# The load of the turned squares is issued by GpSimd, not by SyncE, in the attention of a macaron block

## The edit

The function `load_long` moves from SyncE's program to GpSimd's, with the same waits. SyncE called it between `store_sums(i-1)` and `spread_sums(i-1)`; GpSimd calls it at the head of step `i`, behind the wait for the first scores of step `i` and ahead of `join`, the fetches and the puts of that step (and behind all of those of step `i-1`). `dma_start` of GpSimd goes over GpSimd's own software queue. Buffers and sizes stay as they are.

```diff
--- before.py
+++ after.py
@@ -743,15 +743,6 @@
                 for g in range(P // BLOCK):
                     sp.dma_start(rows[g], turned[g * BLOCK:(g + 1) * BLOCK, :].rearrange("r (j e) -> r j e", e=EACH)).then_inc(turned_stored, 16)
 
-            def load_long(i):
-
-                sp.wait_ge(turned_stored, stored_long(i + 1))
-                if i == 0:
-                    for j in LATE_IN:
-                        sp.wait_ge(y_stored[j], stored(last_in_place(j, NTS[0])))
-                wait(sp, z_ps, i)
-                sp.dma_start(late_t, turned_dram[i % 2]).then_inc(late_loaded, 16)
-
             load_first_tiles()
             for n in range(RING[0], NTS[0]):
                 load_tile(0, n)
@@ -763,7 +754,6 @@
             for i in range(STEPS):
                 if i > 0:
                     store_sums(i - 1)
-                    load_long(i - 1)
                     spread_sums(i - 1)
                 if i < STEPS - 1:
                     store_long(i)
@@ -908,6 +898,15 @@
                 if number_put in UP_AHEAD_OF_PUT:
                     pool.wait_ge(up_ps, UP_AHEAD_OF_PUT[number_put])
 
+            def load_long(i):
+
+                pool.wait_ge(turned_stored, stored_long(i + 1))
+                if i == 0:
+                    for j in LATE_IN:
+                        pool.wait_ge(y_stored[j], stored(last_in_place(j, NTS[0])))
+                wait(pool, z_ps, i)
+                pool.dma_start(late_t, turned_dram[i % 2]).then_inc(late_loaded, 16)
+
             for u in range(U1):
                 pool.wait_ge(routed, u + 1)
                 for t in range(unit_tiles(u).stop - unit_tiles(u).start):
@@ -948,6 +947,8 @@
             for i in range(STEPS):
                 b, s = divmod(i, PAIRS)
                 pool.wait_ge(s_ps, S_USES * i + 1)
+                if i > 0:
+                    load_long(i - 1)
                 if i == 0:
                     join(1)
                 early = 2 if b == 0 else 0
```

## The program it belongs to

```python
x = L0_attn_x                                   # 8 x 512 x 128, float32
x = x + 0.5 * ffn(layernorm(x), Wr, br, W1, b1, W2, b2)
x = x + attn(layernorm(x), W_Q, W_K, W_V, W_O)  # 16 heads of 64
x = x + 0.5 * ffn(layernorm(x), Wr, br, W1, b1, W2, b2)

def attn(x, W_Q, W_K, W_V, W_O):
    q, k, v = (einsum('ahe,bce->bach', W, x) for W in (W_Q, W_K, W_V))
    scores = einsum('bach,baCh->bacC', k, q)
    masked = where(tril(ones((n, n))), scores, -1e10)
    attn = softmax(masked / sqrt(64), axis=-1)
    z = einsum('bacC,baCh->bach', attn, v)
    return einsum('aeh,bach->bce', W_O, z)

def ffn(x, Wr, br, W1, b1, W2, b2):             # 8 experts, the best 2 per token
    weights = softmax over the two highest of (x @ Wr + br)
    return sum over experts e of weights[e] * (relu(x @ W1[e] + b1[e]) @ W2[e] + b2[e])
```

## Where the time went without the edit

| what | before |
|---|---|
| median of three runs (lowest to highest) | 923.51 us (923.21 to 925.56) |
| the profiled execution, its time | 930.75 us |
| the profiled execution, its span | 929.0 us |
| busy: PE / DVE / ACT / POOL | 888.7 / 778.9 / 704.5 / 280.1 us |
| share of the chain that ended last: ACT / PE / DVE / issue / DMA | 30 / 26 / 21 / 11 / 8% |
| DMA queue of SyncE / of GpSimd, share of 16 engines | 51.3% (135.53 MB) / 7.4% (18.17 MB) |
| granted TensorE clock, mean | 0.99 |

### Its profile

The page is one execution under the profiler, slowest core; times in us unless marked ns, Lnnn a source line. Parts: engine busy times, 40 slices in busy tenths (PEclk is TensorE's granted clock), DMA queues, the critical chain, the costliest instruction groups (busy, mean ns, idle before and its releaser), DMA issues.

```text
span 929.0 us, 25311 instructions
## 1 busy us (share of the span) xinstructions
PE 888.7 (96%) x7882; PEld 780.6 (84%) x7882; DVE 778.9 (84%) x3083; ACT 704.5 (76%) x2040; POOL 280.1 (30%) x328
## 2 busy tenths in 40 slices
PE   7999999989999999999999999999999999999994
PEld 6889899868887878888888888888888787999994
DVE  7878788779799899899889889989989997785675
ACT  3787667587878787887888787888787877886980
POOL 4777203142120112222321312210200103667551
PEclk9999999999999999999999999999999999999998
DMA  9777556265566565655556565555554564556757
GB/s 235 233 221 242 174 155 200 65 149 141 159 159 185 134 201 149 180 148 168 156 162 164 155 170 146 174 144 171 140 169 137 169 160 153 159 160 198 217 162 215
DMA packets 141300, 157.43 MB, mean 169 GB/s; under 512 B 35328, under 2 KB 108832, under 8 KB 141168
## 3 DMA queue, kind: packets, MB, share of 16 engines
q1 hardware_dynamic: 128256, 135.53, 51.3%
q0 software_dynamic: 8352, 18.17, 7.4%
q10 hardware_dynamic: 4560, 2.12, 0.8%
HBM read 97.53 MB, written 58.23 MB: 168 GB/s over the span
## 4 chain that ended last, share of the span: by engine, by line
ACT 30%; PE 26%; DVE 21%; issue 11%; DMA 8%; POOL 2%; SPq 1%; DVEq 1%; POOLq 0%; ACTq 0%
ACT arena L1126 19%; PE psum L2380 9%; DVE arena L1955 7%; ACT arena L1136 5%; PE psum L2331 2%; PE psum L2333 2%; PE psum L2332 2%; ACT arena L1120 2%; ACT k_hi L1115 2%; POOL x_slots L852 2%; ACT q_hi L1111 2%; DVE arena L1970 2%; PE psum L2353 2%; DMA inv_dram<-inv_sum 2%; PE psum L2343 1%
## 5 line engine op out<-in xcount | busy, mean ns | idle before, releaser
L1126 ACT ACTIVATE arena<-arena,neg_max 128x512 f32<-128x512 f32 (+3 forms) x512 | 283.3, 568 | 109.6 <-DVE neg_max L1955 109.6
L1955 DVE CUSTOM_DVE_ANT_0 arena<-psum,causal 128x512 f32<-128x512 f32 (+3 forms) x512 | 213.9, 486 | 2.2 <-PE psum L2495 1.9
L1069 ACT ACTIVATE arena<-psum,b_t 128x256 f32<-128x256 f32 (+1 forms) x336 | 120.8, 443 | 37.0 <-PE psum L2333 27.4
L2380 PE MATMUL psum<-w_sb,arena 128*128 x1136 | 143.3, 278 | 0.2
L871 POOL DMA_INDIRECT arena<-y_tiles,y_at x64 | 60.8, 950 | 272.1 <-PE psum L2495 188.0
L2380 PEld LDWEIGHTS psum<-w_sb,arena 128*128 128x128 f32 x1136 | 136.7, 195 | 0.6 <-issue 0.6
L852 POOL DMA_INDIRECT x_slots<-xr,slot x64 | 62.0, 968 | 231.3 <-PE psum L2495 186.9
L1985 DVE TENSOR_TENSOR arena<-psum,arena 128x512 f32<-128x512 f32 x64 | 69.2, 1082 | 43.2 <-PE psum L2559 31.7
L1126 ACT ACTIVATION_READ_ACCUMULATOR arena<-arena,neg_max 128x1 f32 x512 | 104.6, 204 | 0.0
L1136 ACT ACTIVATE arena<-psum 128x512 f32<-128x512 f32 x192 | 99.1, 583 | 0.2 <-PE psum L2536 0.2
L2550 PE MATMUL psum<-arena 128*64 128x384 f32 (+2 forms) x768 | 97.0, 388 | 0.6 <-ACT arena L1136 0.6
(11 more groups left out here) (363 smaller groups left out, 2010.1 us busy)
## 6 DMA issues: line engine op xcount, KB each, us to landing
turned_dram<-arena SPq DMA_DIRECT2D x252, 128.0 KB
y_all<-turned_dram SPq DMA_DIRECT2D x63, 512.0 KB, 4.9
arena<-inv_dram SPq DMA_DIRECT2D x128, 128.0 KB, 3.4
w_raw<-in_L_ffn_W_dram SPq DMA_DIRECT2D x60, 256.0 KB
xg<-x_slots SPq DMA_DIRECT2D x43, 144.0 KB
arena<-in_L_ffn_W_dram SPq DMA_DIRECT2D x24, 256.0 KB
arena<-y_rows SPq DMA_DIRECT2D x16, 256.0 KB, 4.6
y_tiles<-y_all SPq DMA_DIRECT2D x27, 128.0 KB, 1.8
```

Source lines behind the costliest of these rows:

```text
L1069: ins = act.activation(h_t[side(f, n)][:, k, 0:rows], H_BANKS[side(f, n)][k // 2][:, k % 2 * rows:(k % 2 + 1) * rows], ACT.Relu, bias=b1_t ...
L1126: ins = act.activation(prob_tile(i, h, t), prob_tile(i, h, t), ACT.Exp, scale=-1.0, bias=neg_max[i % 2][:, h, t:t + 1], accum_out=row_sum[ ...
L1955: ins = dve.tensor_tensor_reduce(out=prob_tile(i, h, t), in0=score_tile(t, h), in1=causal[:, SEQ - (t + 1) * P:SEQ], scale=-1.0, scalar=-2 ...
L2380: ins = pe.matmul(Y_BANKS[side(f, n)][:, r * D:(r + 1) * D], h_t[side(f, n)][:, k, r * P:(r + 1) * P], w2_sb[:, bass.ds(e * (CHUNKS * D) + ...
```

## A guess before measuring

The prediction took a tight loop of ScalarE, VectorE and TensorE to bound attention in steady steps. Steady steps at 0, give or take 3 us, plus step 1's stall gave +7.5 to +8 us: 931.3 us, range 926 to 943.

## Timing with the edit

Slower: a run takes 0.98% more time than it did.

| | before | changed |
|---|---|---|
| median (lowest to highest), 10 runs each | 926.59 us (923.21 to 929.87) | 935.89 us (932.68 to 940.08) |
| ratio, 95% interval | | 1.0098 (1.0073 to 1.0124) |
| the profiled execution, its time / span | 930.75 / 929.0 us | 945.21 / 943.5 us |

The change makes the kernel about 9.1 us slower (0.0098 of 926.59). The profiled execution of the changed kernel is slower than every timed one, so its trace shows more of the trouble than a typical run has.

The account below looks back on a forecast made before the run.

Parts of the forecast that it names:

- The stall of step 1: Step 1: GpSimd issues the load only after its adds at 201.24 us; TensorE stands 8.5 us, nearly all reaching the end.
- 0.96 us for its issue: GpSimd's issue of the load: claimed to take 0.96 us instead of 0.41, delaying the landing in step 1 by 0.6 us.
- the 0.5 to 1 us that a wait for the sums was to hide: Step 1: about 0.5 to 1 us of TensorE's stall hidden by a wait for the spread sums in the same step.
- The steady steps: Steps after step 1: earlier but slower issue lands the data at about the same time; 0, give or take 3 us.
- The 0.8 us: A steady step: GpSimd can issue the load about 0.8 us before SyncE did, 201.41 against 202.25 us.
- The rival named beforehand: Later steps' slack absorbs step 1's stall, earlier issue removes waits; time near 919 us, chance of faster 0.07.
- 5.1 us of waits: Second half of attend: waited for the load 12 times in 63 steps, 5.1 us, about all an earlier load could return.

## Afterwards

### Why the prediction was right in its sum and wrong in its parts

The forecast was 931.3 us on a kernel before of 923.5, that is 7.8 us slower; the measured ratio of 1.0098 (1.0073 to 1.0124) is 9.1 us. The direction and the size hold, the size in part by luck: one part was put too high, the other at nothing, and the two errors made up for each other. Forecast were 7.5 to 8 us for step 1 and 0 for the rest; with the first load alone moved the kernel was 5.3 us slower. That leaves 3.8 us of the 9.1 for the other loads, and 7.0 on the chip of that run, where the changed kernel was slower by 1.32% (0.87 to 1.76), 12.3 us.

**The main cause is that the load has left an in-order queue that put it in the right place, and this costs twice.** Once it is GpSimd's order that is wrong: in step 1 the load stands behind the join of batch 1. With only this first load moved to GpSimd the kernel took 935.14 us against 930.15, 0.57% (0.39 to 0.76) more, some 5.3 us. And in all steps it is SyncE's order that is lost: sums' store, load, spread, stores. With the first load left on SyncE and the other 62 on GpSimd the kernel was 1.15% (0.73 to 1.57) slower; with the same 62 on GpSimd but the old order of the starts forced by waits it was, on another chip, 0.40% (0.22 to 0.59) slower.

**The stall of step 1: right in mechanism.** The prediction said that GpSimd would issue the load only after its two adds, at 201.2 us, that TensorE would stand 8.5 us, and that 7.5 to 8 us would reach the end. The trace shows the load behind the adds, a wait of 5.6 us, and 6.6 us more in steps 1 and 2. Four terms were off. The adds ended at 199.49 us and not at 201.24, for the fetched rows that they wait for had landed at 196.87 instead of 198.60; in the kernel before, the load of 512 KB was on its way beside those rows. (From the last fetch to the first add it is 5.2 us there and 3.8 us in the changed kernel; with only the first load put back on SyncE it is 5.3 us again.) The load landed 4.0 us after its issue and not 5.5; 0.96 us for its issue was the figure of an indirect transfer, and the plain one took 0.60. These two bring the landing 3.3 us forward. And one term was missing: after standing idle TensorE ran at a granted clock of 0.50 to 0.54, from 203 to 209 us, so the sixteen matmuls that need the load took 1.97 us instead of 1.09. So the stall is 2.9 us shorter than forecast (TensorE too came to its wait 0.4 us earlier), and the clock gives part of it back. Last, the 0.5 to 1 us that a wait for the sums was to hide are not seen: steps 1 and 2 grew by 1.0 us more than TensorE waited. The Trainium skill, "TensorE: Matmul & The Clock Gate", Part 1, describes such a gate, which sets the clock by how busy TensorE has been; the trace agrees, with 0.50 behind the wait and 1.00 again from 209 us.

**The steady steps: this step of the prediction failed.** It put them at "0, give or take 3 us in all", because GpSimd can issue 0.8 us earlier and its issue takes 0.5 us longer. Measured were 8.8 us more in steps 3 to 63 of one profile of the changed kernel and 10.4 in a second. The 0.8 us are not there: they were read at GpSimd's wait for the scores, but the load waits for the stores of the turned squares as well, and in steps 3 to 63 it started 0.56 us behind the sums' store, where SyncE had started it at 0.63. In the mean the landing was as forecast in the first profile: 5.5 us behind the start of the sums' store, and 5.6 in the kernel before (5.9 in the second profile, on another chip). But a mean says little where only the late steps are on the critical path. Two things happen in single steps:
- GpSimd ahead: in four steps of the second profile the load started 0.26 to 0.52 us ahead of the sums' store, whose 4 KB then landed after 4.5 to 5.3 us; in the same four steps of the kernel before it was 2.8 to 3.8. The spread of the sums starts as soon as they land, so VectorE's division is late; the four steps together grew by 2.8 us. With the load made to wait for the sums, all four went back to their old length. It does not cost each time: in one step the load was 0.92 us ahead and nothing was lost.
- GpSimd behind: where the stores of the turned squares land late, the spread overtakes the load. In the first profile of the changed kernel this is step 20: a store lands 5.8 us after its issue, the spread starts 0.11 us ahead of the load, TensorE waits 3.1 us, its granted clock is 0.50 behind that, and steps 20 and 21 are 5.1 us longer than before, more than half of the 8.8. The kernel before has such a late store in step 3, and its order hides it: the load landed in 3.6 us and the step took 9.42. With all loads on GpSimd and the first one issued ahead of the join, the load of step 3 took 5.3 us to land, and the step 12.30. Two kernels with 62 loads on GpSimd, both behind the sums, differ only in whether the spread waits for the load (and in the chip that they ran on): in step 41 a late store cost a step of 10.62 us with the spread ahead, and 9.77 with the load ahead.

The prediction had seen that SyncE's load stood between the two transfers of the sums, and counted only the 0.4 us of its issue there. It took the place for a cost; it was a protection, for while SyncE waited for late stores, the spread and the next stores waited too. The Trainium skill, "DMA: Bandwidth & Descriptors", the section on SWDGE, HWDGE and iDMA, says that transfers issued by software and by hardware feed different queues inside each DMA engine, which takes them in turn. By that rule a small transfer shares the engines with a large one that started first. The 4 KB that took 4.5 us fit it; no run here tells such sharing from another cause.

**The rival named beforehand**, that later slack would swallow the stall and the earlier issue save the waits, for 919 us, did not come: with only the first load moved, steps 3 to 63 took 562.6 us against 561.8, so nothing was made up for. Nor were there 5.1 us of waits to take away: that sum adds 3.8 us of the weight loads' waits and 1.2 us of the matmuls', which overlap.

**What stays open.** With the old order restored 0.40% remain, 3.7 us; its profile has 1.9 us more in steps 3 to 63 than that of the kernel before, and the part of GpSimd's queue itself was not measured. In step 20 of that kernel the load landed after 5.7 us although it went ahead of the spread, and the step took 10.11 us instead of 9.29, so the order alone does not settle every late step. In the second profile of the changed kernel some 6 us of the 10.4 are in neither of the two kinds of steps. How much each kind costs over the whole kernel is known from profiles alone. Why a repair of step 1 alone gave nothing (1.0087 and 1.0115 with the stall gone, 1.0098 and 1.0132 with it) is shown only in part: in three kernels without the stall a store lands late at step 3, and steps 3 and 4 take 22.2 to 22.7 us, against 18.3 us in the three profiles with the stall, which have no late store there. (The kernel before has the late store and takes 18.8 us; the kernel with the order kept has neither stall nor late store.) Why a store lands that late was not tried, nor why the load starts over 2 us behind the sums' store in three steps of the changed kernel's first profile (8, 20 and 32), in one of its second, and in one of the kernel before. That the wait for the sums alone helps is shown in four steps, but not by the intervals of the times.

### What to carry to other kernels

Before a transfer goes to another queue, write down what the old queue's order kept apart: what small, urgent transfer went ahead of it, and what bulk was held behind it. Then look at the new issuer's whole program for the first step as well as for the steady one, for that is where its order differs. And price a transfer that is nearly critical by its late steps and not by its median; here the median from issue to landing was 4.9 us in both kernels, and one late step in the profile after cost 3.5 us.

### What the runs showed of the hardware

A store of 128 KB can land 6 to 7 us after its issue, where the median beside it is 3.3 us, while the DMA engines stand idle. The landing times of the four stores ahead of step 3, in the kernel with the first load ahead of the join:
```profile
DMA to landing us min/median/max: 3.1/3.3/6.8
```
And the stretches that follow, with the share of the DMA engines and GB/s as the last two numbers:
```profile
212.00:214.00 2.00, 2.00 (x21) 1.99 (x20) 2.00 (x9) 0.98 (x3) 0.00 (x0) 1.00 0.10 5
214.00:216.00 2.00, 2.00 (x12) 1.61 (x9) 1.60 (x9) 2.00 (x6) 0.13 (x1) 1.00 0.00 0
```
Plain transfers issued by GpSimd took 0.57 us of its time each, less than the 0.95 us of an indirect one, and could land as fast as SyncE's: the shortest of both was 3.6 us for 512 KB.
